# Moving attention biases out of the products, and two evictions from ScalarE to VectorE

### Which function is being tuned?

```
q = x @ Wq + bq;  k = x @ Wk + bk;  v = x @ Wv + bv      # all nodes
e = edge_attr @ We + be                                  # all edges
alpha = sum_c(q[dst] * (k[src] + e)) / 8                 # 4 heads of 64
alpha = softmax over the edges of one dst
out   = segment_sum((v[src] + e) * alpha) + x @ Ws + bs
```

### What does the change do?

The bias products stay only for the query (256 wide instead of 512) and for h; they are issued after the first product and not ahead of it. Key and value products have no bias. A row k_all, which holds be + bk, is added where edge rows are evicted, and that eviction is VectorE's. What the value then lacks or has too much is constant over a destination's edges, since the weights sum to one, so it is put into the own rows: own_all holds bs + bv - bk. VectorE adds it in the first pass as it evicts own rows. In the second, GpSimd adds it to the loaded residual rows, and VectorE adds those in the same eviction, which replaces its later addition (L1066). The new rows are loaded once and summed by GpSimd in the stage before.

```diff
+            def load_sums():
+                sp.wait_ge(weights_lo, 3)
+                raw = early(e_sv, 0, 4)
...
+            def bias_sums():
+                raw = early(e_sv, 0, 4)
+                pool.wait_ge(sums_in, 16 * 8)
+                step = chain(pool, sums_step, 0, SUM_STEPS)
+                for l in range(2):
+                    step(nc.gpsimd.tensor_tensor(own_all[:, l, :], own_all[:, l, :], raw[:, 2 * l, :], ALU.add))
+                    step(nc.gpsimd.tensor_tensor(own_all[:, l, :], own_all[:, l, :], raw[:, 2 * l + 1, :], ALU.subtract))
+                for l in (0, 1):
+                    step(nc.gpsimd.tensor_tensor(k_all[:, l, :], k_all[:, l, :], raw[:, 2 * l + 1, :], ALU.add))
...
+                def res_rows(t):
+                    b = t % EB
+                    pool.wait_ge(res_in[b], landed(t))
+                    nc.gpsimd.tensor_tensor(e_res[:, b, :], e_res[:, b, :], own_all[:, 1, :], ALU.add).then_inc(res_biased, 1)
...
                 for t in range(-3, TILES):
-                    if t >= 0:
-                        b, u = t % EB, l * TILES + t
-                        act.wait_ge(a_qs, u + 1)
...
-                        nc.scalar.activation(e_sv[:, b, 0:D], QS_BANK[t % 2][:, D:2 * D], ACT.Copy).then_inc(qs_out, 1)
-                        act.wait_ge(a_e, u + 1)
-                        reused(act, v_sum, u, 2)
-                        nc.scalar.activation(e_edge[:, t % 2, :], AE_BANK[t % 2][:, D:2 * D], ACT.Copy).then_inc(e_out, 1)
                     rows_high(t + 1)
...
+                def own_rows(t):
+                    u = l * TILES + t
+                    b = t % EB
+                    dve.wait_ge(a_qs, u + 1)
...
+                    if l:
+                        dve.wait_ge(res_biased, t + 1)
+                    own = e_res[:, b, :] if l else own_all[:, 0, :]
+                    nc.vector.tensor_tensor(e_sv[:, b, 0:D], QS_BANK[t % 2][:, D:2 * D], own, ALU.add).then_inc(qs_out, 1)
+                    dve.wait_ge(a_e, u + 1)
+                    reused(dve, v_sum, u, 2)
+                    nc.vector.tensor_tensor(e_edge[:, t % 2, :], AE_BANK[t % 2][:, D:2 * D], k_all[:, l, :], ALU.add).then_inc(e_out, 1)
...
                     nc.vector.tensor_tensor(e_prod[:, :], QS_BANK[t % 2][:, 0:D], e_prod[:, :], ALU.mult).then_inc(prod, 1)
-                    if l:
-                        dve.wait_ge(res_in[b], landed(t))
-                        nc.vector.tensor_tensor(e_sv[:, b, 0:D], e_sv[:, b, 0:D], e_res[:, b, :], ALU.add).then_inc(res_added, 1)
...
                 for t in range(-4, TILES):
+                    own_rows(t)
                     rows_low(t + 1)
                     if l == 0:
                         rows_factors(t + 3)
...
                 def project(t, out_, bias, w, col, first):
                     width = out_.shape[-1]
-                    nc.tensor.matmul(out_, ones_bf[:, 0:P], bias, start=True, stop=False)
-                    for d, p in PASSES:
-                        for kk in range(2):
-                            last = nc.tensor.matmul(out_, cols(e_inT[:, t % 2, d, :], first + kk), w[:, p, kk, col:col + width],
-                                                    start=False, stop=(d, p, kk) == (HI, HI, 1))
+                    for n, (d, p, kk) in enumerate((d, p, kk) for d, p in PASSES for kk in range(2)):
+                        last = nc.tensor.matmul(out_, cols(e_inT[:, t % 2, d, :], first + kk), w[:, p, kk, col:col + width],
+                                                start=n == 0, stop=(d, p, kk) == (HI, HI, 1))
+                        if n == 0 and bias is not None:
+                            nc.tensor.matmul(out_[:, 0:D], ones_bf[:, 0:P], bias, start=False, stop=False)
                     return last
...
-                    project(t, QS_BANK[q][:, :], bias_mm[:, 2 * l, :], w_qs[l], 0, 2).then_inc(a_qs, 1)
+                    project(t, QS_BANK[q][:, :], bias_mm[:, 2 * l, 0:D], w_qs[l], 0, 2).then_inc(a_qs, 1)
...
-                    project(t, KV_BANK[q][:, :], bias_mm[:, 2 * l + 1, :], w_kv[l], 0, 0).then_inc(a_kv, 1)
+                    project(t, KV_BANK[q][:, :], None, w_kv[l], 0, 0).then_inc(a_kv, 1)
```

More of the change, by code:

```diff
@@ L75, in build @@
         bias_mm = sb("bias_mm", [P, 4, 2 * D], BF16)
+        k_all = sb("k_all", [P, 2, D])
+        own_all = sb("own_all", [P, 2, D])
         src_idx = sb("src_idx", [P, TILES], I32)
@@ L169, in build @@
         rows_known, m_step = sem("rows_known"), sem("m_step")
-        r_step, r_ends, r_cin, r_rows = sem("r_step"), sem("r_ends"), sem("r_cin"), sem("r_rows")
+        r_step, r_bank = sem("r_step"), sem("r_bank")
+        sums_in, sums_step = sem("sums_in"), sem("sums_step")
         x_loaded, y_stored = sems("x_loaded"), sems("y_stored")
@@ L201, in build @@
         hs_psum, hs_done = sem("hs_psum"), sem("hs_done")
-        res_in, res_added = sems("res_in"), sem("res_added")
+        res_in, res_biased = sems("res_in"), sem("res_biased")
         o_stats, o_var, o_dev, o_inv, o_factor = (sem(f"o_{n}") for n in ("stats", "var", "dev", "inv", "factor"))
@@ L337, in dense @@
                         load_x(k + 2)
+            def load_sums():
+                sp.wait_ge(weights_lo, 3)
+                raw = early(e_sv, 0, 4)
+                for l in range(2):
+                    for name, to in (("bs", own_all[:, l, :]), ("bv", raw[:, 2 * l, :]), ("bk", raw[:, 2 * l + 1, :])):
+                        sp.dma_start(to, a[f"L1_gnn_{name}{l + 1}"].rearrange("(o n) -> o n", o=1).to_broadcast([P, D])).then_inc(sums_in, 16)
+                for l in (0, 1):
+                    sp.dma_start(k_all[:, l, :], a[f"L1_gnn_be{l + 1}"].rearrange("(o n) -> o n", o=1).to_broadcast([P, D])).then_inc(sums_in, 16)
             def first_pass(o):
+                if o == 5:
+                    load_sums()
                 if o + 3 < TILES:
@@ L369, in load_res @@
                     u = l * TILES + t
-                    reused(sp, res_added, t, EB)
+                    reused(sp, qs_out, u, EB)
                     sp.dma_start(e_res[:, t % EB, :], rows_of(x1_dst, t * P)).then_inc(res_in[t % EB], 16)
@@ L383, in store_sv @@
                     u = l * TILES + t
-                    sp.wait_ge(res_added, t + 1) if l else sp.wait_ge(qs_out, u + 1)
+                    sp.wait_ge(qs_out, u + 1)
                     sp.wait_ge(v_sum, u + 1)
@@ L494, in dense @@
                     bias(k + 1)
+            def bias_sums():
+                raw = early(e_sv, 0, 4)
+                pool.wait_ge(sums_in, 16 * 8)
+                step = chain(pool, sums_step, 0, SUM_STEPS)
+                for l in range(2):
+                    step(nc.gpsimd.tensor_tensor(own_all[:, l, :], own_all[:, l, :], raw[:, 2 * l, :], ALU.add))
+                    step(nc.gpsimd.tensor_tensor(own_all[:, l, :], own_all[:, l, :], raw[:, 2 * l + 1, :], ALU.subtract))
+                for l in (0, 1):
+                    step(nc.gpsimd.tensor_tensor(k_all[:, l, :], k_all[:, l, :], raw[:, 2 * l + 1, :], ALU.add))
             def first_pass(o):
+                if o == 50:
+                    bias_sums()
                 gather_src(o + 3)
@@ L548, in bias_rows @@
                                             ALU.add).then_inc(n_biased, 1)
+                def res_rows(t):
+                    if not 0 <= t < TILES:
+                        return
+                    b = t % EB
+                    pool.wait_ge(res_in[b], landed(t))
+                    nc.gpsimd.tensor_tensor(e_res[:, b, :], e_res[:, b, :], own_all[:, 1, :], ALU.add).then_inc(res_biased, 1)
+                if l == 1:
+                    pool.wait_ge(sums_step, SUM_STEPS)
                 for t in range(-4, TILES):
@@ L553, in _ @@
                         bias_rows(t + 3)
+                    else:
+                        res_rows(t + 1)
                 for k, q in quarters(at, IN_SOFTMAX[l], 0, 1):
@@ L737, in _ @@
                 for t in range(-3, TILES):
-                    if t >= 0:
-                        b, u = t % EB, l * TILES + t
-                        act.wait_ge(a_qs, u + 1)
-                        if t >= EB:
-                            act.wait_ge(sv_out[b], landed(u - EB))
-                        nc.scalar.activation(e_sv[:, b, 0:D], QS_BANK[t % 2][:, D:2 * D], ACT.Copy).then_inc(qs_out, 1)
-                        act.wait_ge(a_e, u + 1)
-                        reused(act, v_sum, u, 2)
-                        nc.scalar.activation(e_edge[:, t % 2, :], AE_BANK[t % 2][:, D:2 * D], ACT.Copy).then_inc(e_out, 1)
                     rows_high(t + 1)
@@ L962, in last_slots @@
                 elif n == 1:
-                    dve.wait_ge(r_ends, 1)
+                    dve.wait_ge(r_bank, 1)
                     step = chain(dve, r_step, 3, 4)
@@ L969, in last_slots @@
                 elif n == 2:
-                    dve.wait_ge(r_cin, 1)
+                    dve.wait_ge(r_bank, 2)
```

(24 more changed lines are left out.)

### What does the profiler show before the change?

How to read it: one execution, slowest core, us unless ns; L and a number is a source line. 1 busy time by engine, 2 the same in 40 slices (tenths; PEclk the granted TensorE clock), 3 DMA queues, 4 the chain that set the end, 5 groups by cost and what they waited for, 6 DMA issues and landing times. The chain is left out here.

```text
span 2427.4 us, 46360 instructions
## 1 busy us (share of the span) xinstructions
PE 2130.9 (88%) x12226; PEld 1717.2 (71%) x12226; DVE 1938.7 (80%) x6669; ACT 1398.5 (58%) x3397; POOL 1432.2 (59%) x1510
## 2 busy tenths in 40 slices
PE   4999998999999998899999997667799999985553
PEld 4888887888888887788888786444477777762221
DVE  7999998999999998777777777788556665668997
ACT  4776776777777777566666564444333333324443
POOL 7888876887544443666666661434444444426886
PEclk9999999999999999899999999777799999995555
DMA  7665664665655544455555553688555555546674
GB/s 198 178 189 173 197 191 136 190 184 182 192 190 188 184 156 141 147 172 169 174 176 172 158 176 120 215 248 254 170 166 167 167 166 166 166 137 178 204 204 121
DMA packets 303029, 428.59 MB, mean 177 GB/s; under 512 B 47428, under 2 KB 204240, under 8 KB 302768
## 3 DMA queue, kind: packets, MB, share of 16 engines
q1 hardware_dynamic: 262768, 335.62, 44.2%
q0 software_dynamic: 40000, 90.00, 13.3%
HBM read 244.82 MB, written 182.53 MB: 176 GB/s over the span
## 5 line engine op out<-in xcount | busy, mean ns | idle before, releaser
L641 ACT ACTIVATE d_x<-d_x,d_rs 128x256 f32<-128x256 f32 x784 | 407.8, 600 | 93.6 <-DVE d_rs L845 93.6
L1347 PE MATMUL bank<-w_qs,e_inT 128*128 128x512 f32 (+1 forms) x1800 | 435.6, 383 | 0.0
L456 POOL TENSOR_TENSOR d_x<-d_x,b_all 128x1024 f32<-128x1024 f32 x98 | 241.2, 2461 | 201.0 <-DMA d_x<-in_x 199.9
L1410 PE MATMUL bank<-e_rhs,e_eq 128*128 128x260 f32 x400 | 205.9, 611 | 169.6 <-DVE e_z L1157 112.2
L1347 PE MATMUL bank<-w_kv,e_inT 128*128 128x512 f32 x1200 | 347.8, 425 | 0.0
L1212 PE MATMUL bank<-d_x1T,w_qs 128*128 128x512 f32 x1176 | 347.2, 441 | 0.0
L1233 PE MATMUL bank<-w_qs,d_hT 128*128 128x256 f32 x2352 | 346.4, 298 | 0.0
L1347 PEld LDWEIGHTS bank<-w_qs,e_inT 128*128 128x128 f32 x1800 | 308.3, 191 | 41.2
L1233 PEld LDWEIGHTS bank<-w_qs,d_hT 128*128 128x128 f32 x2352 | 311.2, 194 | 2.9 <-issue 0.8
L743 ACT ACTIVATE e_sv<-bank 128x256 f32<-128x256 f32 x200 | 77.2, 386 | 395.6 <-PE bank L1347 395.6
L1014 DVE TENSOR_TENSOR e_inT<-bank,e_inT 128x512 fp32r<-128x512 f32 x200 | 137.8, 689 | 209.2 <-ACT e_inT L707 205.0
(11 more groups left out here) (171 smaller groups left out, 4833.8 us busy)
## 6 DMA issues: line engine op xcount, KB each, us to landing
self_val<-e_sv SPq DMA_DIRECT2D x200, 256.0 KB, 2.6
c_in<-self_val SPq DMA_DIRECT2D x200, 256.0 KB, 3.7
d_x<-in_x SPq DMA_DIRECT2D x98, 512.0 KB
out<-d_x SPq DMA_DIRECT2D x97, 512.0 KB, 3.3
e_row<-in_dst_rows SPq DMA_DIRECT2D x300, 64.0 KB, 4.4
e_attr<-in_attr SPq DMA_DIRECT2D x100, 128.0 KB
z_table<-c_in SPq DMA_DIRECT2D x100, 128.0 KB, 4.6
z_table<-e_z SPq DMA_DIRECT2D x100, 128.0 KB
```

Of the source, the lines that this page charges most:

```text
L456: nc.gpsimd.tensor_tensor(v, v, b0_all[:, None, :].to_broadcast([P, J, D]), ALU.add).then_inc(x_biased, 1)
L641: last = nc.scalar.activation(v, v, ACT.Identity, bias=d_rs[:, 1, which, j:j + 1], scale=d_rs[:, 0, which, j:j + 1])
L1347: last = nc.tensor.matmul(out_, cols(e_inT[:, t % 2, d, :], first + kk), w[:, p, kk, col:col + width], start=False, stop=(d, p, kk) == (HI ...
L1410: nc.tensor.matmul(TOT_BANK[t % TB][:, 0:CW], e_eq[:, t % EB, :], e_rhs[:, t % EB, :], start=True, stop=True).then_inc(c_tot, 1)
```

### How fast was the old version?

| what | value |
| --- | --- |
| median of 3 runs | 2422.67 us (2417.59 to 2426.64) |
| profiled execution, its span | 2429.17 us, 2427.4 us |
| busy: PE, DVE, ACT, POOL | 88%, 80%, 58%, 59% |
| score tiles of the first pass | from 983 us to about 1490 us, granted clock 1.00 for most of it |
| score tiles of the second pass | from about 1740 us to 2171 us, granted clock 1.00 for most of it |
| ScalarE evicts own rows or edge rows, each (L743, L746) | 386 ns, 384 ns |
| VectorE adds 128x256 out of a bank (L1060) | 414 ns |
| VectorE's moments, both parts (1204.85 us) | 0.75 us and 0.25 us |
| VectorE's low halves, both (L1014, L1016) | 685 ns, 281 ns |

### What happened to the run time?

Slower: a run takes 0.99% more time than it did.

The changed kernel takes 2445.07 us, median of 3 runs (2441.44 to 2453.25), against 2422.67 us. The ratio is 1.0099, 95% interval 1.0075 to 1.0123: slower by about 1%, where a gain of 16 us was forecast.

What follows compares the result with a forecast made beforehand. TensorE was taken to set the first pass's time, with a two-tile loop limiting the gain, and a latency loop the second's. 2422.7 - 10 (first pass) - 8 (second) + 2 (GpSimd's sums) = 2407 us, range 2384 to 2426.

Steps and rivals of the forecast that it cites:

- the two new evictions (about 0.75 us): First pass: VectorE's added evictions, between its moments (about 1.0 us) and the low halves (about 0.9 us), about 0.75 us.
- two-tile loop: First pass: edge transpose, GpSimd's gather and bias, VectorE's work, TensorE to the next transpose; 9.7 us, 4.85 us per tile.
- its longest term: First pass: from the edge transpose's end, through GpSimd's gather and bias rows, to VectorE's moments, 4.45 us.
- TensorE's saving: First pass: without kv bias and half of the query bias, about 0.3 us per tile less, 4.96 to 4.65 us.
- What the evictions cost by their place in VectorE's order: First pass: evictions behind the moments keep the tile at 4.85 us; about 0.1 us gained for each of 100 tiles.
- GpSimd's extra sums: Early in the kernel: the extra bias sums on GpSimd may cost 2 us.
- The second pass: A pure loop of latency, 4.36 us per tile; kv bias outside it, half of the query bias inside; 8 us gain.
- half of the query bias: Second pass: the half taken out lies inside the latency loop, worth 0.07 to 0.1 us per tile.
- The way to a slower kernel that the prediction named: First pass: evictions behind moments waiting for GpSimd delay low halves and h; 5.1 us per tile, about 2431 us; slower 0.08.

### Why was the prediction wrong?

**The main cause.** In the first pass VectorE's small product of mean and inverse deviation, which reads two tensors from SBUF, came to lie on GpSimd's bias addition, and waited it out: 53 of 100 times, 75 us in all, where it had been 6 times and 10.8 us. With that product rewritten to read one tensor and a scalar per row, and nothing else altered, the changed kernel took 2414.13 us in place of 2445.07. The same rewriting of the kernel before gave 2421.54 us in place of 2423.67, a difference that its interval doesn't tell from none.

**The step that failed** was "the two new evictions (about 0.75 us)": the prediction added them to VectorE's share of a two-tile loop at their own length, and took every other instruction there to keep the length it had. It had no term for a small instruction among them that has to wait out GpSimd's addition. The sum of that loop was right for a tile without a stall: 4.85 us forecast, 4.84 us measured. Nor does that look like luck: its longest term, from the end of the edge transpose to VectorE's moments, was put at 4.45 us, and is 4.45 us there in the kernel after too (1046.57 to 1051.02). But the 0.75 us also moved what follows. Before, the product started 1.35 us ahead of the addition's recorded start in the median, and 65 of 100 starts lay between 1.33 and 1.36 us ahead. A usual pair, timeline, before:

```profile
1206.81 0.16 DVE L1045 SCALAR_TENSOR_TENSOR e_rs<-e_mv,e_rs 128x2 f32<-128x2 f32 x1
...
1208.14 1.32 POOL L547 TENSOR_TENSOR c_in<-c_in,b_all 128x512 f32<-128x512 f32 x1
```

After, the median is 0.65 us ahead. In the kernel after, 45 of 100 products started 0.73 us or more ahead and took 0.16 to 0.23 us. All 52 that started from 0.72 us ahead to 0.21 us behind took 1.13 to 2.05 us and ended 0.02 to 0.04 us after the addition. Not all of the shift is the evictions' own: with the product rewritten so that nothing stalls, the median is 1.01 us ahead, and 15 of 100 starts lie in that window. So the evictions alone moved the product by about 0.35 us, to the edge of the window, and the rest came with the stalls.

That a stall keeps itself going is read from the timeline and not tested by itself: behind it, scores, moments and the next tile's evictions came late, TensorE waited for e_edge ahead of h, and the pair of tiles took 11.05 us where it took 9.68 us without.

**Why that product and no other.** The product with two SBUF inputs took up to 2.05 us, the pair with one tensor input never over 0.34 us in the same place, and VectorE's additions out of a bank stayed between 0.39 and 0.43 us throughout. The Trainium skill, page "SBUF — State Buffer", section "Who interferes with whom", says that a VectorE instruction with two SBUF inputs contends with a GpSimd instruction that reads SBUF. The Trainium skill, page "SBUF — State Buffer", section "SBUF: two separate sides", says that whichever of the two comes second waits for the whole of the other. The runs agree on which instruction waits, and that it waits to the other's end. They don't agree on who comes first, if one goes by the records: 30 of the 53 products that stalled start ahead of the addition's record.

**TensorE's saving was right in kind.** About 0.3 us per tile of the first pass was forecast, for the bias products taken out. With the evictions left to ScalarE as plain copies the first pass went from 496.6 to 474.7 us, 0.22 us per tile, and the kernel to 2401.35 us. There too 11 products stalled.

**What the evictions cost by their place in VectorE's order was right in kind.** The prediction kept 0.1 of the 0.3 us in the first pass, 10 us. Without stalls the change gives 488.2 us against 496.6 us there, 8 us, and 2414.13 us in all. So the account is: biases out of the products, 2423.67 to 2401.35 us (-22); evictions on VectorE, to 2414.13 us (+13, or somewhat more, since the step before still has 11 stalls); the stalls, to 2445.07 us (+31). GpSimd's extra sums, put at 2 us, cost nothing that shows: the first pass begins at 961.2 us where it began at 961.5.

**The second pass gained nothing where 8 us was forecast.** The prediction put half of the query bias at 0.07 to 0.1 us of each tile. For the half that stayed this was about right: left out altogether, it gave 0.12 us per tile, 4.36 to 4.24 us. But the half that was taken out gave nothing. From the first load of the query product to the first load of the edge product it took 1.27 us without any bias product, 1.39 us before, with the whole one in first place, and 1.40 us after, with half of it in second place. So the whole product cost 0.12 us where the prediction had about 0.22 us for it: that term was mis-sized. One reading of the loads is that the bias product used to come first, with a weight load of 0.10 us, and the loads of the next product ran behind it, while now a load of 0.19 us comes first with nothing ahead of it. The order alone was not changed in a run, so that the order eats the gain of the halving is not shown.

**The way to a slower kernel that the prediction named** was that the evictions, queued behind the moments, hold the low halves and h, with 2431 us. The direction was right, and TensorE's wait ahead of h was seen (0.23 and 0.98 us), but not the mechanism: without stalls that order leaves the change faster than before, by 0.44%.

### What carries over to other kernels?

Before work is put on VectorE, list its instructions that read two tensors from SBUF and where GpSimd's tensor operations lie beside them; a tiny one that clears such an operation by a fraction of a microsecond is a cliff, and any delay ahead of it should be priced with the whole GpSimd operation: here 1.13 to 2.05 us for a product of 0.16 us. Write such small products with a scalar per partition, which took 0.33 us for two and never waited. And when a cheap product that opens an accumulation is moved or halved, don't price it at its share of a stream of products: here the whole one was worth 0.12 us where it stood, and half of it in second place as much.

### What was not expected of the hardware?

- The product stalled also when it started up to 0.72 us before the addition's recorded start, while the record still shows GpSimd's second gather. From 0.73 us on ahead it never did. The profile calls GpSimd's spans rough, so whether the addition claims something early or its record starts late is open. It may go with the gather: the last addition of the pass has 2.33 us of idle time ahead of it in place of a gather, and there a product that began just ahead of it and overlapped it did not stall. The lines, from the kernel before, stand below. The same happened once with the evictions on ScalarE (product at 1446.19, addition at 1446.27); two cases don't settle it. Gathers alone don't do it: in the second pass before, VectorE's addition of two SBUF tensors (L1066) never took over 0.418 us in 100 tiles, 90 of which lie wholly inside a gather.
- In the kernel after one product started outside that window and took 1.44 us (1488.92); it ran into another GpSimd addition of 2.39 us that had begun at 1487.95, and ended 0.02 us after it.
- The number of stalls differs between two kernels with the same first pass, one execution each: 53 in the changed kernel, 71 in the one that also leaves out the query's bias in the second pass. The first pass has two rhythms, 4.84 and 5.5 us per tile, and slips between them.

Timeline, before, the last addition of the first pass:

```profile
1464.04 0.16 DVE L1045 SCALAR_TENSOR_TENSOR e_rs<-e_mv,e_rs 128x2 f32<-128x2 f32 x1
...
1464.08 1.29 POOL L547 TENSOR_TENSOR c_in<-c_in,b_all 128x512 f32<-128x512 f32 x1 [2.33 <-DMA c_in<-z_table,dst_at]
```
